# One set of expert rows with results scattered by place number, a second set of PSUM banks, weights loaded ahead, and half of the score sums on TensorE

### What does this kernel compute?

```python
# layer 1, attention: for each token, between its 16 heads of 16
scores = einsum('bshd,bstd->bsht', q, k) / sqrt(16)
attn = einsum('bsht,bstd->bshd', softmax(scores), v).reshape(b, s, 256)
x = layernorm(x + attn @ wo.T)
# layer 1, experts
logits = x @ gate_w.T                       # 64 experts
topv, topi = top_k(logits, 8)
W = zeros(N, 64); W[n, topi[n]] = softmax(topv[n])
gu = einsum('nh,eih->nei', x, gu_w)         # 64 gate and 64 up columns an expert
inter = silu(gate) * up
out = einsum('nei,ehi->nh', inter * W[:, :, None], dp_w)
out = out + sigmoid(x @ sh_gate1_w.T) * shared_expert(x)
x = layernorm(x + out)
```

### What does the change do?

The two sets become one: one table with room for 2048 rows an expert, 8 shared steps and 96 routed steps (32 pairs of first blocks, 64 of blocks past the first), all behind the attention's tiles. Each scattered row is 257 words long: 256 values and a place number, 8 x token + choice. It comes from a copy that ScalarE makes (`stage`). The table is blanked with rows that hold a place number out of range, in 16 levels of 64 x 128 rows; tile t waits only for the levels that it can reach. GpSimd scatters each result block by the place numbers that came with the rows, and leaves out those out of range; so a token's eight results lie together, and the combination reads 1 MB in one plain transfer for a tile, after all steps. Weights have a ring of their own of 14 pairs, filled ahead. Tiles 3 to 14 use a second set of three banks in turn. The sums of the eight score heads whose products GpSimd makes are taken by TensorE, with 16 accumulating products with the identity, in place of two reductions on VectorE.

```diff
-CHUNKS = 2
-ROWS = 1024
-OVER = 64
+ROWS = 2048
+OVER = 128
...
+WIDE = 256 + 1
+NOWHERE = 1 << 20
+LEVELS = ROWS // P
+PLACES = 2048 * TOP
...
+ALONE = 3
...
+    def place(self, kind, t):
+        return BANKS[kind] + (3 if ALONE <= t < self.T - 1 and t % 2 else 0)
...
+    def _sums(self, pe, t):
+        pe.wait_ge(self.prod_pool, 2 * t + 2)
+        pe.wait_ge(self.summed, t + 1)
+        n = self.SCORE_POOL
+        for j in range(HD):
+            mm = pe.matmul(self.bank("qk", t)[:, 0:HEADS * n], self.ident[:],
+                           self.prod[:, 0:n, :, j].rearrange("p h g -> p (h g)"), start=j == 0, stop=j == HD - 1)
+        mm.then_inc(self.scores_ready, 1)
...
+            if "stage" in steps:
+                act.wait_ge(self.x_new, t + 1)
+                if t >= 2:
+                    act.wait_ge(self.scattered[t % 2], 16 * TOP * (t // 2))
+                stage = self.stage[:, t % 2]
+                nc.scalar.copy(stage[:, :, 0:256], self.X[:, t, :].unsqueeze(1).broadcast_to([P, TOP, 256]))
+                nc.scalar.activation(stage[:, :, 256].bitcast(I32), self.dest[:], ACT.Copy, bias=float(P * TOP * t)).then_inc(self.staged, 1)
...
-                        pool.wait_ge(self.cleared_rows[ch], 16 * CLEARS)
+                    pool.wait_ge(self.staged, t + 1)
+                    if step == "scatter0" and t % 4 == 0:
+                        pool.wait_ge(self.cleared_rows[t // 4], 16 * LEVELS // 4)
                     for kk in ks:
-                        pool.indirect_dma_start(self.xs[ch][:], bass.IndirectOffsetOnAxis(self.idx[:, t, kk:kk + 1], 0),
-                                                self.X[:, t, :], None).then_inc(self.scattered[ch], 16)
+                        pool.indirect_dma_start(self.xs[:], bass.IndirectOffsetOnAxis(self.idx[:, t, kk:kk + 1], 0),
+                                                self.stage[:, t % 2, kk, :], None).then_inc(self.scattered[t % 2], 16)
...
-            for step, h, count in (("sum0", slice(0, n), 1), ("sum_dve", slice(2 * n, HEADS), None), ("sum1", slice(n, 2 * n), 2)):
-                if step in steps:
-                    if count:
-                        dve.wait_ge(self.prod_pool, 2 * t + count)
-                    dve.wait_ge(self.prod_dve, t + 1)
-                    nc.vector.tensor_reduce(score[:, h], self.prod[:, h], AX.X, ALU.add).then_inc(self.summed, 1)
+            if "sum_dve" in steps:
+                h = slice(2 * n, HEADS)
+                dve.wait_ge(self.prod_dve, t + 1)
+                nc.vector.tensor_reduce(score[:, h], self.prod[:, h], AX.X, ALU.add).then_inc(self.summed, 1)
...
-    RING = 5
-    STEPS = PAIRS + SHARED
+    RING = 8
+    W_RING = 14
+    Y_RING = 6
+    STEPS = SHARED + PAIRS
...
+    def fetch_x(self, sp, i):
+        r, xs = i % self.RING, self.xs
+        if i >= self.RING:
+            sp.wait_ge(self.sent[r], self.sent_by(i - self.RING))
...
+    def fetch_results(self, sp, u):
+        if u >= 4:
+            sp.wait_ge(self.combined, u - 3)
+        sp.dma_start(self.G[u % 4], self.z[P * TOP * u:P * TOP * (u + 1), :].rearrange("(p k) n -> p k n", k=TOP)).then_inc(self.collected[u % 4], 16)
...
-            act.dma_start(self.ys[ch][256 * p:256 * p + 256, :].rearrange("(b s) n -> s b n", s=P), y).then_inc(self.ystored[i % 3], 16)
...
-    def gather(self, pool, u):
...
+    def pool(self, pool, n):
+        i = n - 3 - SHARED
+        if 0 <= i < PAIRS:
+            pool.wait_ge(self.y_out, 2 * (i + 1))
+            r = i % self.RING
+            for blk in range(2):
+                pool.indirect_dma_start(self.z[:], bass.IndirectOffsetOnAxis(self.xb[:, r, blk, 256:257].bitcast(I32), 0),
+                                        self.yev[:, i % self.Y_RING, blk, :], None,
+                                        bounds_check=PLACES - 1, oob_is_err=False).then_inc(self.sent[r], 16)
...
+                rows = xs[0:SPARE, :].rearrange("(e s p) n -> s p e n", e=EXPERTS, p=P)
+                def clear(level):
+                    sp.dma_start(rows[level], blank[:].unsqueeze(1).broadcast_to([P, EXPERTS, WIDE])).then_inc(cleared_rows[level // 4], 16)
+                for level in range(4):
+                    clear(level)
                 sp.wait_ge(attention.xl_out, T)
...
+                for level in range(4, LEVELS):
+                    clear(level)
+                sp.wait_ge(ffn.xl_out, 2 * ffn.NCH)
+                experts.fetch_shared(sp)
+                for i in range(experts.W_RING):
+                    experts.fetch_w(sp, i)
+                sp.wait_ge(spare_cleared, 16)
+                for i in range(2):
+                    sp.wait_ge(heads.scattered[i], 16 * TOP * T // 2)
+                for i in range(PAIRS):
+                    experts.fetch_x(sp, i)
+                    j = i + experts.W_RING - experts.RING
+                    if experts.W_RING <= j < PAIRS:
+                        experts.fetch_w(sp, j)
+                for r in range(experts.RING):
+                    sp.wait_ge(experts.sent[r], experts.sent_by(PAIRS - experts.RING + r))
+                for u in range(4):
+                    experts.fetch_results(sp, u)
+                for u in range(T):
+                    if u + 4 < T:
+                        experts.fetch_results(sp, u + 4)
+                    experts.store(sp, u)
```

More of the change, by code:

```diff
@@ L650 @@
 LOWEST = -3.0e38
-CHUNKS = 2
-ROWS = 1024
-OVER = 64
+ROWS = 2048
+OVER = 128
 STATIC_PAIRS, OVER_PAIRS = EXPERTS // 2, OVER // 2
 PAIRS = STATIC_PAIRS + OVER_PAIRS
-SHARED = 16 // CHUNKS // 2
+SHARED = 8
 SPARE = EXPERTS * ROWS
-ALL_ROWS = SPARE + P * (OVER + 1)
-FILL = 256
+ALL_ROWS = SPARE + P
+WIDE = 256 + 1
+NOWHERE = 1 << 20
+LEVELS = ROWS // P
+PLACES = 2048 * TOP
 GROUP = 8
-BOUNDED = "at most 64 blocks lie past the first ones, so the table holds rows up to SPARE + 128 * 64; experts are cut to 63"
-ZERO = FILL * 256 // P
-CLEARS = EXPERTS // 16 + 1
+BOUNDED = "the table cuts rows to SPARE and experts to 63"
 PLAN = {
[L666 to L669, removed]
+    "project_qk": 0, "rotate": 1, "rope_out": 1, "score0": 1, "score1": 2, "score_dve": 2, "sum_dve": 4, "sums": 5, "lower": 6,
+    "exp": 6, "project_v": 7, "v_out": 7, "normalize": 7, "value_dve": 8, "value_pool": 8, "values0": 10, "values1": 12, "a_out": 13,
+    "output": 14, "statistics": 15, "power": 15, "scale": 17, "turn_x": 17, "x_out": 17, "logits": 17, "logits_out": 17, "best": 18,
+    "rank": 19, "stage": 18, "place": 22, "index": 22, "scatter0": 24, "extract": 25, "weigh0": 26, "weigh1": 27, "weigh2": 28, "scatter1": 28,
 }
-LAST = 27
+LAST = 28
 SPACING = 8
@@ L685, with __init__ @@
     SCATTER_FIRST = 4
-    def __init__(self, k, c, X, XH, XL, ident, half, cos, sin, wh, wl, wo, router, banks, x_split, consts, xs, cleared_rows):
+    def __init__(self, k, c, X, XH, XL, ident, half, cos, sin, wh, wl, wo, router, banks, more_banks, x_split, consts, xs, cleared_rows):
         nc = k.nc
@@ L730, in __init__ @@
         self.over = b("block_over", [EXPERTS, OVER])
[L731 to L740, removed]
+        self.rows = b("block_row_f", [1, OVER])
+        self.off = b("block_row", [1, OVER], I32)
+        self.exp = b("block_expert", [1, OVER], I32)
+        self.stage = b("rows_to_send", [P, 2, TOP, WIDE])
         def sem(name):
@@ L763, in __init__, with bank @@
         self.order = self._bank_order()
-    def bank(self, kind):
-        return self.banks[BANKS[kind]]
-    PE_ORDER = ("project_qk", "table", "turn_x", "logits", "values0", "rank", "values1", "output", "project_v")
+    def place(self, kind, t):
+        return BANKS[kind] + (3 if ALONE <= t < self.T - 1 and t % 2 else 0)
+    def bank(self, kind, t):
+        i = self.place(kind, t)
+        return self.banks[i] if i < 3 else self.more_banks[i - 3]
+    PE_ORDER = ("project_qk", "table", "turn_x", "logits", "values0", "rank", "values1", "sums", "output", "project_v")
     def _bank_order(self):
-        uses = {0: [], 1: [], 2: []}
+        uses = {i: [] for i in range(6)}
         for t, s in enumerate(self.starts):
@@ L776, in _bank_order @@
                                ("xT", "turn_x"), ("logit", "logits"), ("rank", "rank")):
-                uses[BANKS[kind]].append((s + PLAN[step], self.PE_ORDER.index(step), kind, t))
-        for ch, s in enumerate(self.tables):
-            uses[BANKS["table"]].append((s, self.PE_ORDER.index("table"), "table", ch))
+                uses[self.place(kind, t)].append((s + PLAN[step], self.PE_ORDER.index(step), kind, t))
+        last = self.T - 1
+        uses[self.place("table", last)].append((self.table_at, self.PE_ORDER.index("table"), "table", last))
         before = {}
@@ L800, in at @@
                  if 0 <= slot - s <= LAST]
[L801 to L802 removed]
+        return tiles
     def pe(self, pe, slot):
[L806 removed]
+        tiles = self.at(slot)
         made = {"turn_x": self._turn_x, "logits": self._logits, "rank": self._rank, "output": self._output,
```

(100 more changed lines are left out.)

366 lines of the change are left out of this document (139 added, 227 removed).

### What does the profiler show before the change?

How to read it: one execution, slowest core, us unless ns; L and a number is a source line. 1 busy time by engine, 2 the same in 40 slices (tenths; PEclk the granted TensorE clock), 3 DMA queues, 4 the chain that set the end, 5 groups by cost and what they waited for, 6 DMA issues and landing times.

```text
span 1165.8 us, 16971 instructions
## 1 busy us (share of the span) xinstructions
PE 855.7 (73%) x5600; PEld 726.0 (62%) x5600; DVE 677.9 (58%) x1718; ACT 384.3 (33%) x846; POOL 426.8 (37%) x451
## 2 busy tenths in 40 slices
PE   5999999989866786778498789787877667676000
PEld 4888877656656675667387678676766556565000
DVE  4455542765678897767866666433367445433544
ACT  4333334323121101133244463443544444443000
POOL 0001113421257776653225243322024422322775
PEclk8999999999879789769689889788898998979555
DMA  5199406980001111146465667688698999986332
GB/s 178 51 382 368 135 1 221 382 276 1 1 19 55 55 46 46 55 145 179 147 191 187 215 204 218 196 257 288 211 307 290 350 350 299 305 288 198 102 105 86
DMA packets 164377, 215.30 MB, mean 185 GB/s; under 512 B 15554, under 2 KB 138178, under 8 KB 164290
## 3 DMA queue, kind: packets, MB, share of 16 engines
q1 hardware_dynamic: 117186, 147.08, 39.1%
q0 software_dynamic: 12288, 33.57, 8.7%
q10 hardware_dynamic: 34816, 33.56, 8.3%
HBM read 111.14 MB, written 103.02 MB: 184 GB/s over the span
## 4 chain that ended last, share of the span: by engine, by line
PE 45%; DVE 17%; DMA 9%; issue 9%; POOL 8%; ACT 4%; SPq 3%; ACTq 0%; POOLq 0%; DVEq 0%
PE bank L835 10%; DMA sb_w_block<-in_experts 9%; PE bank L1269 6%; POOL sb_prod L1357 5%; DVE sb_pv L1091 4%; PE attention_o L389 4%; PE bank L1286 4%; PE bank L1259 4%; PE attention_s L362 3%; PE bank L520 3%; PE bank L538 2%; DVE sb_inter_block L1329 2%; PE bank L823 2%; DVE sb_junk_places L1145 1%; DVE bank L1053 1%
## 5 line engine op out<-in xcount | busy, mean ns | idle before, releaser
L1329 DVE TENSOR_TENSOR sb_inter_block<-sb_gated_block,bank 64x256 f32<-64x256 f32 x272 | 115.3, 424 | 242.5 <-ACT sb_gated_block L1304 232.8
L1269 PE MATMUL bank<-sb_x_block_T,sb_w_block 128*128 128x128 f32 x1088 | 164.1, 300 | 0.0
L1357 POOL DMA_INDIRECT sb_prod<-results,sb_result_index x128 | 124.6, 974 | 99.1 <-DMA results<-sb_y_block 61.0
L1269 PEld LDWEIGHTS bank<-sb_x_block_T,sb_w_block 128*128 128x128 f32 x1088 | 152.9, 217 | 0.1
L1259 PE MATMUL bank<-sb_ident,sb_x_block 128*128 128x128 f32 x512 | 93.5, 312 | 76.7 <-DMA sb_w_block<-in_experts 57.7
L987 POOL DMA_INDIRECT rows<-sb_X,sb_row_index x128 | 125.6, 981 | 49.7 <-issue 33.4
L1286 PE MATMUL bank<-sb_w_block,sb_inter_block 64*128 64x128 f32 x1088 | 107.3, 320 | 35.0 <-DVE sb_inter_block L1329 18.5
L835 PE MATMUL bank<-sb_ident,sb_pv 128*128 128x128 f32 x1024 | 129.8, 288 | 0.0
L835 PEld LDWEIGHTS bank<-sb_ident,sb_pv 128*128 128x128 f32 x1024 | 125.5, 203 | 3.7 <-issue 2.6
L1298 ACT COPY sb_x_block_T<-bank 128x512 f32<-128x512 f32 x136 | 79.5, 585 | 130.3 <-PE bank L1259 117.1
L1259 PEld LDWEIGHTS bank<-sb_ident,sb_x_block 128*128 128x128 f32 x512 | 64.2, 159 | 93.2 <-issue 64.8
(11 more groups left out here) (210 smaller groups left out, 1502.9 us busy)
## 6 DMA issues: line engine op xcount, KB each, us to landing
rows<-sb_zero SPq DMA_DIRECT2D x8, 4096.0 KB, 26.8
results<-sb_y_block ACTq DMA_DIRECT2D x128, 256.0 KB, 4.6
sb_w_block<-in_experts SPq DMA_DIRECT2D x72, 384.0 KB, 5.4
sb_w_block<-in_experts SPq DMA_DIRECT2D x128, 192.0 KB, 3.8
rows<-sb_zero SPq DMA_DIRECT2D x2, 8320.0 KB, 43.1
sb_x_block<-rows SPq DMA_DIRECT2D x64, 256.0 KB, 4.1
sb_x_block<-rows SPq DMA_DIRECT2D x128, 128.0 KB, 3.4
sb_xf<-in_xT SPq DMA_DIRECT2D x4, 512.0 KB, 7.7
```

Of the source, the lines that this page charges most:

```text
L1269: mm = pe.matmul(self.p_gu[m % 2][:, P * blk:P * blk + P], self.w[:, r, blk, P * kc:P * kc + P], self.xT[:, m % 2, P * (2 * blk + kc):P * ...
L1329: nc.vector.tensor_tensor(self.inter[rows, m % 2, :], self.gated[64:128, m % 2, :], self.p_gu[m % 2][64:128, 0:256], ALU.mult).then_inc(se ...
L1357: pool.indirect_dma_start(self.G[:, u % 2, kk, :], None, self.ys[ch][:], bass.IndirectOffsetOnAxis(self.heads.idx2[:, u, kk:kk + 1], 0)).t ...
```

### What were the times without the change?

| | before |
|---|---|
| median of 3 runs (lowest to highest) | 1175.29 us (1172.03 to 1178.7) |
| the profiled execution: time, span | 1167.62 us, 1165.8 us |
| busy of the span: TensorE, VectorE, GpSimd, ScalarE | 73%, 58%, 37%, 33% |
| mean granted clock of TensorE | 0.871 |
| moved by DMA | 215.30 MB |
| first score products of tile 0, of tile 1 | 259.89 us, 309.54 us |
| last row scatter of tile 15 begins | 807.87 us |
| first result gather | 844.84 us |
| last matmul, end of span | before 1100 us, 1165.8 us |

### What happened to the run time?

The kernel now needs 18.8% more time.

The changed kernel takes 1393.74 us (median of four runs, 1387.43 to 1402.52), the kernel before 1173.66 us on the same chip: a ratio of 1.188, 95% interval 1.179 to 1.197. It is slower by 220 us, where 1,035 us was forecast. All ratios in this document are of runs in the chip's faster state; one run of the last experiment was in the slower one and counts in its median only.

What follows compares the result with a forecast made beforehand. TensorE and GpSimd were to limit tiles to 20 us: last scatter near 657 us, rows fetched from 665, 270 us of routed steps to 935, then combination and drain to about 1,030. Predicted 1,035 us, range 980 to 1,110.

Steps and rivals of the forecast that it cites:

- the last tile's scatters: End of the attention: tile 1's scores at 309 us, then 14 x 20 + 68, so the last scatter ends near 657 us.
- The blanking: Table blanking, 50 to 135 MB: at 349 GB/s twelve late levels from 214 us need 290 us, ending near 505.
- rows of 1,028 bytes blank and load at half that rate: Strongest way to a slower kernel: last levels end near 795 us, time near 1,200 us; chance of slower 0.05.
- Load at half that rate: Loading part of the slower-kernel case: rows of 1,028 bytes also load at half the 349 GB/s; chance of slower 0.05.
- The tile period: Attention over heads: about 23.8 us a tile before, 20 us with a second bank set, TensorE and GpSimd the limits.
- The size of the sums on TensorE: Attention tiles: 32 more TensorE records of about 0.133 us, 4.3 us a tile; VectorE loses about 2.4 us.
- The expert steps: Behind the attention: 96 routed steps at 2.8 us, 270 us from 665 to 935 us; GpSimd needs 2.5 a step.
- The combination: After the expert steps: sixteen tiles at about 5 us each, plus 15 us of latency and drain, to about 1,030 us.
- The loss of overlap: First expert set no longer overlaps the attention, but 136 steps become 104, with eight shared ones in the attention's tail.

Runs made afterwards that it cites:

- the last experiment: The changed kernel (257-word rows, all 16 levels blanked) with only the sums and their step plan back on VectorE: 1386.78 us, 1.183 of before.

### Why was the prediction wrong?

The main cause is the rows' start. The place number made a table row 1,028 bytes long, so 15 of 16 rows start off a multiple of 64 bytes in DRAM, and blanking fell from 349 GB/s (rows of 1,024 bytes before) to 163; with rows of 1,088 bytes it ran at 351. In transfers measured by themselves, 4,096 rows of 1,028 bytes took 46.9 us back to back and 14.3 us when one started every 1,088 bytes; whether it is the start itself, or the end of one row meeting the start of the next in the same 32 bytes, no run separates. With rows of 1,088 bytes alone the kernel took 1,191 us in place of 1,394: 203 us. The second cause is the sums on TensorE, with the step plan that came with them: a tile's period became 31.1 us in place of 20.8. They cost next to nothing while the blanking holds the tiles back (1,387 us with them alone undone, 7 us less), and 136 us once it does not (1,191 to 1,055 us). With both undone the kernel takes 1,055 us, 0.902 of before (0.899 to 0.906).

| us | rows of 1,028 bytes | rows of 1,088 bytes |
|---|---|---|
| sums on TensorE | 1,394 | 1,191 |
| sums on VectorE | 1,387 | 1,055 |

The miss stands wholly ahead of the expert steps: the last tile's scatters were forecast to end near 657 us and begin at 1015.6 us, while what follows them was forecast at 373 us and took 372.

Step by step:

- **The blanking.** The forecast took 349 GB/s from blanks of 1,024-byte rows, 290 us for twelve late levels from 214 us, over by 505 us. This step failed. A level (8.4 MB) took 51 us, the first four delayed the small constant tables behind them in SyncE's queue, and the last level was ready at 943.8 us. The very case was named as the way to a slower kernel, "rows of 1,028 bytes blank and load at half that rate", and given too small a chance. The rate of 1,024-byte rows that each start on a boundary was no evidence for rows that do not. Its price, 1,200 us, was too low by 194 us: it had the last level at 795 us, because it started the late levels at 214 us at 48 us each, where they start at 260.9 us and are ready 683 us later, 57 us each; it left out the constants behind the first levels (the attention over heads began at 279 us, 56 us later than before); and it kept a tile at 20 us for those behind the wait.
- **"Load at half that rate"** did not happen: in the steps, which read rows of 1,028 bytes and load weights, the DMA moved 315 to 349 GB/s, and the first and the last scatter of the steps' results begin 253 us apart with rows of 1,028 bytes and with rows of 1,088 alike. The loss was seen on writes.
- **The tile period.** 23.8 us before and 20 us after were forecast; 20.8 and 31.1 us were measured. The first error is one of reading: the two starts that the table of the profile before calls tile 0 and tile 1 (259.89 and 309.54 us) are those of tiles 1 and 2, tile 0's being at 223.15 us, and 23.8 us is the mean of the starts from 309.54 to 499.96 us, the first of which are spread by the end of the feed-forward layer. The second is the step that failed: the cost of the sums was added to TensorE's busy time, and the period taken from the fullest engine. But the period is a loop. Values, sums, maximum, exponential and value products follow each other, one tile behind the next, and the change took a reduction that ran beside TensorE's values and put it behind them. Nor did the second set of banks bring 20 us: with both losses undone and the second set kept, tiles stand 21.0 to 24.6 us apart, 19.9 to 23.2 before. No run takes that set away alone.
- **The size of the sums on TensorE.** 4.3 us a tile was forecast from the rate of the value products; 7.0 us was measured. At the same granted clock of 1.00 (the higher of the two levels) 32 records of the sums took 6.99 us and 32 of the values 3.63 us. The sums read their moving operand with a step of 16 words, where the values' moving operand, the identity, is read without one. That the step is what doubles them was not tried. A further 2.4 us come from the first half of the values, 6.23 us against 3.79: the clock granted in it was 0.57 (near the lower level), after 7.24 us of waiting for VectorE's scaling.
- **The expert steps.** 2.8 us a routed step was forecast; 76 steps in 1060 to 1260 us are 2.63 us each; TensorE's transposes wait 35.8 us there, now for rows and not for weights. Right.
- **The combination.** 95 us with latency was forecast; from the last matmul (1286.9 us) to the end of the span are 101 us. Right.
- **The loss of overlap** between two expert sets was taken to be worth less than the 32 steps saved. The 1,055 us, with one table behind the attention, show that the change as a whole can afford this loss; what the steps saved, the weights loaded ahead and the plain combination each give back was not separated.

The Trainium skill, "DMA: Bandwidth & Descriptors", section "How a descriptor splits into AXI transactions", gives the vendor's account that a descriptor which doesn't start on a 256-byte boundary also fetches the bytes from the boundary below to its start, unused. These runs, of writes to DRAM, agree that the start counts and not the length, but not on the boundary: three of four 1,088-byte rows start off a multiple of 256 bytes, and they moved 351 GB/s, no less than the 349 of before.

### What carries over to other kernels?

A word added to a row costs more than its bytes when it moves the start of every following row off a boundary: pad the row, and measure the rate of just that pitch before relying on a rate of "about the same" rows. Work moved to another engine is to be placed in the loop that sets the period, not only added to that engine's busy time. Where two losses hide behind each other, undoing one alone can show nothing (7 us of 136 here), so undo both as well.

### What did the runs show of the hardware?

- Writes from SBUF to DRAM of 4,096 rows, one transfer at a time: 14.3 to 14.4 us when rows start on multiples of 64 bytes (1,028 and 1,088 bytes every 1,088), and 43 to 47 us for rows of 1,024 or 1,028 bytes on multiples of 4. Rows of 1,056 bytes, on multiples of 32, took 18.5 us, but 0.90 MB of GpSimd's scatters went beside them and the engines moved 347 GB/s in all (456 to 470 us), so no loss is shown there. Where between 4 and 32 bytes the limit lies was not tried.
- Rows of 2,056 bytes, on multiples of 8, took 76.2 us, with 2.63 MB of scatters beside them that held 21% of the engines' time. An estimate: the other 60 us are 36 us more than 8.42 MB take at 350 GB/s, and the packed 1,028-byte rows took 35 us more than theirs (46.9 us, 4.21 MB). So the loss looks like a price for each row and not one that grows with its bytes; one transfer is little to go by.
- Rows of 1,024 bytes with the 32 experts exactly 2 MiB apart took 17.8 us, longer than the 14.4 us of the longer 1,088-byte rows. The Trainium skill, "DMA: Bandwidth & Descriptors", section "Latency and other measured facts", has HBM-to-HBM copies slow down when the rows of neighbouring partitions lie at large powers of two, 2 MiB among them. Here it is the rows of one partition that lie so; the transfer points the same way, and no run separates it.
- DMA's busy share doesn't tell a bad rate from a good one: from 200 to 270 us it stood at 1.03 with 179 GB/s in the changed kernel, and at 1.13 with 351 GB/s in the kernel with both losses undone.
